# Reset and update gates of a GRU by seven block products instead of eight; the low part of the new state made by DVE in the next item

### What is the reference?

```python
h = jnp.maximum(_layernorm(x, axis=-1), 0.0)        # (32, 512, 256)
A = (adj != 0).astype(x.dtype)                      # (32, 512, 512)
for i in range(3):
    m = jnp.einsum('bnd,de->bne', h, weight[i])
    aggr = jnp.einsum('bst,bsd->btd', A, m)
    gi = aggr @ w_ih.T + b_ih                       # (.., 768): r, z, n
    gh = h @ w_hh.T + b_hh
    r = sigmoid(i_r + h_r)
    z = sigmoid(i_z + h_z)
    n = tanh(i_n + r * h_n)
    h = (1.0 - z) * n + z * h
out = x + h
```

### Which lines change?

The reset and update gates, for both halves of the nodes, are a product of a 2x2 block matrix of weights (state and aggregate by r and z) and a 2x2 block matrix of activations (state and aggregate by first and second 256 nodes): eight block products of 256 by 256 by 256. They are now made from seven (Strassen's scheme in Winograd's form). Four sums of weights are made and split once at the start (three of them for each layer). Four sums of activations (t1 to t4, tiles t_sb, 512 elements per partition each) are made in each item by DVE, their high part by ScalarE, their low part by GpSimd. A block product is twelve matmuls of 256 columns. Partial sums are copied by ScalarE from PSUM and added by DVE (u4, z2). The candidate's products keep their 512 columns and number, 24 per item. The elementwise update runs on both feature halves at once; the new state's parts are made in the next item, high by ScalarE and low by DVE. The sum of the parts of the first state goes from DVE to GpSimd, and scales are smaller so that sums fit float16.

```diff
-H_SCALE = 2.0 ** 11
-AGG_SCALE = 2.0 ** 2
+H_SCALE = 2.0 ** 3
+AGG_SCALE = 2.0
+W_SCALE = 2.0 ** 12
...
+        t_sb = sb("t_sb", [P, FORMS, DC, HN], F32)
+        t_hi = sb("t_hi", [P, FORMS, DC, HN], F16)
+        t_lo = sb("t_lo", [P, FORMS, DC, HN], F16)
+        agg_ps = bank("agg_ps", [P, DC, N], F32)
+        a_ps = bank("a_ps", [P, DC, HN], F32)
+        b_ps = bank("b_ps", [P, DC, HN], F32)
+        p_ps = bank("p_ps", [P, DC, HN], F32)
+        hn_ps = [bank(f"hn_ps{j}", [P, N], F32) for j in range(DC)]
+        in0_ps = bank("in0_ps", [P, N], F32)
+        in_ps = [in0_ps[:, :], agg_ps[:, 1, :]]
...
+            def t1_low(p, q):
+                pool.wait_ge(t1_hi_ready, items(p, q))
+                pool.tensor_tensor(t_lo[:, 0, :, :], t_sb[:, 0, :, :], t_hi[:, 0, :, :],
+                                   ALU.subtract).then_inc(t1_lo_ready, 1)
+            def t_low(p, q, k):
+                pool.wait_ge(t_hi_ready, sums(p, q, k))
+                pool.tensor_tensor(t_lo[:, k, :, :], t_sb[:, k, :, :], t_hi[:, k, :, :],
+                                   ALU.subtract).then_inc(t_lo_ready, 1)
+            def form_low(l, k):
+                pool.wait_ge(form_hi_ready, 3 * l + k + 1)
+                pool.tensor_tensor(form_lo[:, l, k, :, :], form_sb[:, k, :, :], form_hi[:, l, k, :, :],
+                                   ALU.subtract).then_inc(form_lo_ready, 1)
+            def item(p, q, first, last):
+                l = q // 2
+                for k in range(1, FORMS):
+                    t_low(p, q, k)
+                if first and q == 0:
+                    rstd(0, 1)
+                if first and q % 2 == 1 and l + 1 < LAYERS:
+                    for k in range(FORMS - 1):
+                        form_low(l + 1, k)
+                if l == 1 and not last:
+                    rstd(p + 1, q % 2)
+                if q == 0:
+                    sum_h0(p, 1, first)
+                if q == ITEMS - 1 and not last:
+                    sum_h0(p + 1, 0)
+                if q < ITEMS - 1 or not last:
+                    t1_low(*following(p, q))
+            def pair(p, first=False, last=False):
...
+            def state_hi(p, q, first):
                 l, m = q // 2, q % 2
...
+                act.wait_ge(h_new, items(p, q))
+                if l == 0 and not first:
+                    act.wait_ge(fin_turned[m], fin_turns(p - 1))
+                act.activation(hT_hi[m][(l + 1) % 2][:, :, :], hT[m][:, :, :], ACT.Copy).then_inc(h_hi_ready, 1)
+            def t1_high(p, q):
+                act.wait_ge(t1_ready, items(p, q))
+                act.activation(t_hi[:, 0, :, :], t_sb[:, 0, :, :], ACT.Copy).then_inc(t1_hi_ready, 1)
+            def t_high(p, q, k):
+                act.wait_ge(t_ready, sums(p, q, T_ORDER[k]))
+                act.activation(t_hi[:, k, :, :], t_sb[:, k, :, :], ACT.Copy).then_inc(t_hi_ready, 1)
+            def r_gate(src, t, done):
+                for j in range(DC):
+                    act.activation(r_sb[:, j, t * HN:(t + 1) * HN], src[:, j, :], ACT.Sigmoid, bias=bsum[:, j:j + 1],
+                                   scale=gate_unscale[:, 0:1]).then_inc(done, 1)
+            def z_gate(src, t, done):
...
+                if not (first and q == 0):
+                    state_hi(*before(p, q), first)
+                act.wait_ge(m1_ready, items(p, q))
+                if first and q == 0:
+                    act.wait_ge(b_covered, 1)
+                act.activation(b_ps[:, :, :], a_ps[:, :, :], ACT.Copy).then_inc(m1_copied, 1)
+                t_high(p, q, 1)
+                t_high(p, q, 2)
+                act.wait_ge(m5_ready, items(p, q))
+                act.activation(m5_sb, p_ps[:, :, :], ACT.Copy).then_inc(m5_copied, 1)
+                t_high(p, q, 3)
+                if l == LAYERS - 1 and not last:
                     act.wait_ge(ln_centered, graphs(p + 1, m))
                     ln_hi(m)
-                gates(p, q, 0, first, last)
+                if first and q % 2 == 0 and l + 1 < LAYERS:
+                    split_layer(l + 1)
+                act.wait_ge(r1_ready, items(p, q))
+                r_gate(a_ps, 0, r1_sig)
                 if first and q == 0:
                     act.wait_ge(ln_centered, 2)
                     ln_hi(1)
...
+                elif q < ITEMS - 1 or not last:
+                    t1_high(*following(p, q))
+                act.wait_ge(r2_ready, items(p, q))
+                r_gate(p_ps, 1, r2_sig)
+                act.wait_ge(z2_ready, items(p, q))
+                z_gate(z2_sb, 1, z2_sig)
+                for j in range(DC):
+                    act.wait_ge(pre_ready, halves(p, q, j))
+                    act.activation(n_sb[:, j, :], pre_sb[:, j, :], ACT.Tanh,
+                                   bias=bih_sb[:, 2 * DC + j:2 * DC + j + 1],
+                                   scale=gate_unscale[:, 0:1]).then_inc(n_tanh, 1)
+                if first and q % 2 == 1 and l + 1 < LAYERS:
+                    split_forms(l + 1)
+                act.wait_ge(z1_ready, items(p, q))
+                z_gate(b_ps, 0, z1_sig)
...
+            def t1_sum(p, q):
+                l, m = q // 2, q % 2
+                if l == 0:
+                    dve.wait_ge(h0_summed, graphs(p, m))
+                dve.tensor_tensor(t_sb[:, 0, :, :], hT[m][:, :, HN:N], hT[m][:, :, 0:HN],
+                                  ALU.subtract).then_inc(t1_ready, 1)
+            def t32_sum(p, q):
+                m = q % 2
+                dve.scalar_tensor_tensor(out=t_sb[:, 2, :, :], in0=agg_ps[:, :, HN:N], scalar=AGG_SCALE / H_SCALE,
+                                         in1=hT[m][:, :, HN:N], op0=ALU.mult, op1=ALU.subtract).then_inc(t_ready, 1)
+                dve.wait_ge(t_ready, sums(p, q, 1))
+                dve.tensor_tensor(t_sb[:, 1, :, :], t_sb[:, 2, :, :], hT[m][:, :, 0:HN],
+                                  ALU.add).then_inc(t_ready, 1)
+            def t4_sum(p, q):
+                dve.wait_ge(t_ready, sums(p, q, 2))
+                dve.scalar_tensor_tensor(out=t_sb[:, 3, :, :], in0=agg_ps[:, :, 0:HN], scalar=AGG_SCALE / H_SCALE,
+                                         in1=t_sb[:, 1, :, :], op0=ALU.mult, op1=ALU.subtract).then_inc(t_ready, 1)
+            def low_agg(p, q, j):
+                dve.scalar_tensor_tensor(out=agg_lo[:, j, :], in0=agg_ps[:, j, :], scalar=AGG_SCALE / H_SCALE,
+                                         in1=agg_hi[:, j, :], op0=ALU.mult,
+                                         op1=ALU.subtract).then_inc(agg_lo_ready, 1)
+            def state_lo(p, q):
+                l, m = q // 2, q % 2
+                dve.wait_ge(h_hi_ready, items(p, q))
+                dve.tensor_tensor(hT_lo[m][(l + 1) % 2][:, :, :], hT[m][:, :, :], hT_hi[m][(l + 1) % 2][:, :, :],
+                                  ALU.subtract).then_inc(h_lo_ready, 1)
+            def gate_n(p, q, j):
+                dve.wait_ge(hn_ready, halves(p, q, j))
+                dve.scalar_tensor_tensor(out=pre_sb[:, j, :], in0=hn_ps[j][:, :], scalar=bhn[:, j:j + 1],
+                                         in1=r_sb[:, j, :], op0=ALU.add, op1=ALU.mult).then_inc(gated, 1)
             def pre_n(p, q, j):
...
                 dve.wait_ge(in_ready, halves(p, q, j))
                 dve.wait_ge(gated, halves(p, q, j))
...
+                dve.tensor_tensor(pre_sb[:, j, :], in_ps[j], pre_sb[:, j, :], ALU.add).then_inc(pre_ready, 1)
+            def update(p, q):
                 l, m = q // 2, q % 2
...
+                dve.wait_ge(n_tanh, halves(p, q, DC - 1))
+                dve.scalar_tensor_tensor(out=dif_sb[:, :, :], in0=n_sb[:, :, :], scalar=H_SCALE, in1=hT[m][:, :, :],
+                                         op0=ALU.mult, op1=ALU.subtract).then_inc(dif_ready, 1)
+                dve.wait_ge(z2_sig, halves(p, q, DC - 1))
+                dve.wait_ge(z1_sig, halves(p, q, DC - 1))
+                dve.wait_ge(dif_ready, items(p, q))
+                dve.tensor_tensor(dif_sb[:, :, :], z_sb[:, :, :], dif_sb[:, :, :], ALU.mult).then_inc(zdif_ready, 1)
+                dve.wait_ge(zdif_ready, items(p, q))
+                if l > 0:
+                    dve.wait_ge(h_lo_ready, items(p, q - 2))
+                dve.scalar_tensor_tensor(out=hT[m][:, :, :], in0=n_sb[:, :, :], scalar=H_SCALE, in1=dif_sb[:, :, :],
+                                         op0=ALU.mult, op1=ALU.subtract).then_inc(h_new, 1)
             def item(p, q, first, last):
                 l, m = q // 2, q % 2
                 ahead = l == 1 and not last
+                start = first and q == 0
+                if not start:
+                    dve.wait_ge(t_lo_ready, sums(*before(p, q), 3))
+                dve.wait_ge(agg_hi_ready, halves(p, q, DC - 1))
+                t32_sum(p, q)
                 for j in range(DC):
...
+                    low_agg(p, q, j)
+                t4_sum(p, q)
+                if not start:
+                    state_lo(*before(p, q))
+                if start:
```

(155 more changed lines are left out.)

261 lines of the change are left out of this document (111 added, 150 removed).

### Where does the old version spend its time?

The page is one execution under the profiler, slowest core; times in us unless marked ns, Lnnn a source line. Parts: engine busy times, 40 slices in busy tenths (PEclk is TensorE's granted clock), DMA queues, the critical chain, the costliest instruction groups (busy, mean ns, idle before and its releaser), DMA issues.

```text
span 1855.2 us, 22402 instructions
## 1 busy us (share of the span) xinstructions
PE 1845.9 (99%) x8547; PEld 841.2 (45%) x8547; DVE 1220.1 (66%) x2033; ACT 700.9 (38%) x1008; POOL 33.5 (2%) x42
## 2 busy tenths in 40 slices
PE   9999999999999999999999999999999999999998
PEld 5444444444444444444444444444444444444443
DVE  7666666666666666666666666666666666666655
ACT  4343333433333343333333334333343333433333
POOL 0000000000000000000000000000000000000000
PEclk9999999999999999999999999999999999999999
DMA  5424242232423333242333422333324242241311
GB/s 166 113 46 125 57 113 68 61 108 64 117 57 83 87 79 102 59 106 61 79 102 79 102 56 69 103 78 102 79 45 122 59 110 71 56 113 36 78 46 46
DMA packets 337750, 153.16 MB, mean 83 GB/s; under 512 B 270656, under 2 KB 321088, under 8 KB 337728
## 3 DMA queue, kind: packets, MB, share of 16 engines
q1 hardware_dynamic: 337728, 152.88, 32.9%
HBM read 69.47 MB, written 16.78 MB: 46 GB/s over the span
## 4 chain that ended last, share of the span: by engine, by line
PE 99%; DVE 1%; ACT 0%; issue 0%; POOL 0%; POOLq 0%; DVEq 0%
PE agg_ps L727 9%; PE agg_ps L729 9%; PE r_ps L710 4%; PE r_ps L712 4%; PE r_ps L711 4%; PE z_ps L712 4%; PE hn_ps L702 4%; PE z_ps L701 4%; PE z_ps L710 4%; PE hn_ps L701 4%; PE r_ps L702 4%; PE z_ps L711 4%; PE in_ps L712 4%; PE in_ps L711 4%; PE r_ps L701 4%; PE z_ps L702 4%
## 5 line engine op out<-in xcount | busy, mean ns | idle before, releaser
L374 ACT ACTIVATE r_sb<-r_ps,bsum,gate_unscale 128x512 f32<-128x512 f32 x192 | 147.8, 770 | 408.5 <-PE r_ps L712 408.5
L727 PE MATMUL agg_ps<-mask,nat_hi 128*128 128x512 f16 x768 | 291.1, 379 | 0.0
L729 PE MATMUL agg_ps<-mask,nat_lo 128*128 128x512 f16 x768 | 291.1, 379 | 0.0
L505 DVE SCALAR_TENSOR_TENSOR pre_sb<-hn_ps,bhn,r_sb 128x512 f32<-128x512 f32 x192 | 144.0, 750 | 219.3 <-ACT r_sb L374 219.3
L378 ACT ACTIVATE n_sb<-pre_sb,bih_sb,gate_unscale 128x512 f32<-128x512 f32 x192 | 156.0, 813 | 331.6 <-DVE pre_sb L509 331.6
L387 ACT ACTIVATE hT_hi<-hT 128x512 f16<-128x512 f32 x190 | 119.6, 629 | 300.7 <-DVE hT L526 300.7
L531 DVE SCALAR_TENSOR_TENSOR hT_lo<-hT,hT_hi 128x512 f16<-128x512 f32 x190 | 131.6, 692 | 133.2 <-ACT hT_hi L387 133.2
L524 DVE TENSOR_TENSOR dif_sb<-z_sb,dif_sb 128x512 f32<-128x512 f32 x192 | 132.9, 692 | 87.4 <-ACT z_sb L381 77.2
L381 ACT ACTIVATE z_sb<-z_ps,bsum,gate_unscale 128x512 f32<-128x512 f32 x192 | 147.5, 768 | 84.4 <-PE z_ps L712 84.3
L509 DVE TENSOR_TENSOR pre_sb<-in_ps,pre_sb 128x512 f32<-128x512 f32 x192 | 132.8, 692 | 23.6 <-PE in_ps L712 7.1
L520 DVE TENSOR_TENSOR dif_sb<-hT,n_sb 128x512 f32<-128x512 f32 x128 | 88.3, 690 | 88.4 <-ACT n_sb L378 88.4
(11 more groups left out here) (100 smaller groups left out, 2703.2 us busy)
## 6 DMA issues: line engine op xcount, KB each, us to landing
adj_in<-adj SPq DMA_DIRECT2D x32, 1024.0 KB, 8.1
x_in<-x SPq DMA_DIRECT2D x32, 512.0 KB, 3.9
x_out<-x SPq DMA_DIRECT2D x32, 512.0 KB, 3.9
out<-x_out SPq DMA_DIRECT2D x32, 512.0 KB, 2.9
nat_hi<-hT_hi SPq DMA_TRANSPOSE x64, 3.2
nat_lo<-hT_lo SPq DMA_TRANSPOSE x64, 3.2
w_sb<-w_t SPq DMA_DIRECT2D x3, 256.0 KB, 4.8
wih_sb<-wih_t SPq DMA_DIRECT2D x2, 384.0 KB, 4.3
```

The lines of the kernel that those rows point to most:

```text
L374: act.activation(r_sb[:, j, :], r_ps[:, :], ACT.Sigmoid, bias=bsum[:, j:j + 1], scale=gate_unscale[:, 0:1]).then_inc(r_sig, 1)
L505: dve.scalar_tensor_tensor(out=pre_sb[:, j, :], in0=hn_ps[:, :], scalar=bhn[:, j:j + 1], in1=r_sb[:, j, :], op0=ALU.add, op1=ALU.mult).the ...
L727: pe.matmul(agg_ps[j][:, :], nat_hi[m][:, j, c, :], mask[m][:, c, :], start=c == 0, stop=False)
L729: mm = pe.matmul(agg_ps[j][:, :], nat_lo[m][:, j, c, :], mask[m][:, c, :], start=False, stop=c == SC - 1)
```

### What were the times without the change?

| | |
|---|---|
| time, median of 3 | 1856.37 us (1856.18 to 1857.57) |
| profiled execution | 1857.03 us, span 1855.2 us, granted clock 0.999 |
| TensorE (PE) | 1845.9 us busy, 8547 matmuls |
| VectorE (DVE) | 1220.1 us busy, 66% |
| ScalarE (ACT) | 700.9 us busy, 38% |
| GpSimd (POOL) | 33.5 us busy, 42 instructions |
| chain that ended last | PE 99%, DVE 1% |

### What happened to the run time?

Slower: a run takes 8.8% more time than it did.

The changed kernel takes 2019.97 us (2018.73 to 2020.43, 4 runs) against 1856.88 us (1856.18 to 1857.57, 4 runs): a ratio of 1.0877, 95% interval 1.0858 to 1.0896. It is 163 us slower. The forecast was slower, 1872 us, and its range ended at 1945.

The account below looks back on a forecast made before the run. TensorE, busy 99%, bounds the kernel before; the change leaves DVE little room. 96 items of 19.1 us with GpSimd's hold-up make 1834 us, plus 33 for start and end and 5 to 10 more start: 1872 us, range 1800 to 1945.

Parts of the forecast that it names:

- a half-width matmul takes half the time: TensorE's gate products: six of 88 matmuls per item go, leaving 17.7 us of 19.0 if 256 columns cost half.
- DVE's passes without any hold-up: Item paced by DVE's round trips with TensorE, GpSimd not interfering: 18.5 us, 1776 us over all items.
- The strongest way to the other side: GpSimd doesn't hold DVE up, items stay 18.5 us, 1818 us in all; faster was given 0.38.
- the hold-up: GpSimd's four passes per item and DVE's exclude each other on SBUF; half a pass lost makes an item 19.1 us.
- its lower bound of 1.0 us: Each of GpSimd's four passes per item was put at at least 1.0 us by its nearest profile row.
- The start: Before the steady items: some 5 to 10 us more, on top of 33 us for start and end.

### Why was the prediction right in direction and far too small?

**The main cause.** GpSimd's new passes and DVE's passes on SBUF keep each other waiting, right where DVE has its side work (output, mask, low part of the layernorm) ahead of u4, a partial sum for which TensorE waits. With GpSimd's three low-part passes and its sum of the first state's parts cut to 2 elements, all else kept, the kernel took 1806.65 us instead of 2019.97: 213 us, more than the whole loss of 163 us against the kernel before. The low-part passes alone are 149.5 us of it (1870.44 us with them short), the sum, cut after them, the other 63.8. Cutting them short also takes away direct waits for GpSimd, but those are the smaller part: DVE's idle time for the sum falls from 24.5 us to 0.6, TensorE's for a low part only from 9.0 to 8.4, while the busy time of DVE's unchanged passes falls by 165.5 us, from 1627.4 to 1461.9. With both short the mask is back from 2115 to 1223 ns, the layernorm's low part (nat_lo) from 2110 to 1217, the output (x_out) from 1609 and 1121 to 686 and 688, TensorE's wait for u4 falls from 180.4 to 20.9 us and the granted clock rises from 0.967 to 0.994. The Trainium skill, "SBUF — State Buffer", section "SBUF: two separate sides", says that a GpSimd operation and a DVE operation with two SBUF inputs or in a two-port mode exclude each other for a whole instruction. The traces agree: nat_lo and x_out (two inputs from SBUF) and the mask (one input, but 2048 elements in the 1.22 us that other passes need for 1024) were lengthened, while the statistics (406 ns) and the passes with one input from PSUM (682 ns) were not. One nat_lo of 1.21 us took 3.14 beside a sum on GpSimd and ended 1.08 us after it, as it would if it had to wait for the whole of it.

**That a half-width matmul takes half the time, so that the gates' saved matmuls are worth 1.3 us per item.** Right. Matmuls of 256 columns come every 0.109 us against 0.216 for 512, and the two items of a pair without output or mask passes take 17.80 and 17.99 us against 18.99 before.

**That DVE's passes without any hold-up would make an item 18.5 us.** Near, a little too high: with GpSimd's long passes gone the mean of a pair's items is 108.8 / 6 = 18.1 us. The strongest way to the other side was this kernel without the hold-up, forecast at 1818 us, and that measured 1806.65 us. So the direction of the forecast hung on the hold-up alone, and the hold-up is what made the kernel slower: the direction was right for the reason given.

**The term that failed: that the hold-up costs half a pass, 0.6 us per item.** It measured 2.35 us per item (122.9 less 108.8 us per pair, over 6). Over 96 items that is some 168 us more than forecast; the item without hold-up was 0.4 us too long, which takes back some 36, and the start some 19 too short (24 us, below, against 5). Together they make about the 148 us between forecast and measurement. Three things were mis-sized in the term. First, DVE doesn't lose half a pass once. In the worst item, the first of a pair, GpSimd runs three low-part passes and then the sum of the first state's parts (2.56 us), DVE runs four output passes, and DVE's four take 6.25 us instead of 2.5. Second, a GpSimd pass was priced at its lower bound of 1.0 us from a pass over 4 elements; over 512 it is 1.16 us where nothing holds it up, and the sum, over 1024, takes 2.1 to 3.1, where DVE had made it in 1.22 before. This sum, in two items of six, wasn't counted at all. The Trainium skill, "GPSIMD Engine Reference", section "Performance versus the Vector engine", gives 4497 ns for an addition over 2048 elements, an estimated 1.12 us for 512, near the measured 1.16; it would have priced the pass better. Third, the chance that the wait lowers TensorE's clock was left out.

**What the clock adds.** After the waits of 4.65 and 2.59 us the granted clock is 0.50, and the next 15 matmuls, a block product and a quarter, run at 0.213 us each. With matmuls in the waits of the first and fifth item, the fifth fell from 22.15 to 20.57 us, 1.6, and the first, where the item ahead of it kept the full clock, from 24.28 to 22.80, 1.5. Two such items in a pair make about 3 of the 14.1 us that the hold-up costs a pair. TensorE's wait for u4 is the greater part: 180.4 less 20.9 us, or 10.6 per pair. The lower clock comes from the wait, and goes with it. Filling only two of four waits gave back 14 us of the time in all, because the lower clock then followed the other two in most pairs.

**Amount or place.** That DVE has too much work in all was the rival. The same passes on the same engines, with output, mask and low part behind u4 instead of ahead of it, took 1877.36 us, 142.6 less. So what counted most was where DVE's long passes met GpSimd's, not their number. Even so the kernel stays 1.1% over the one before: TensorE then waits 73.4 us for z2, another partial sum that DVE makes, in part because DVE stands idle for 61.5 us until GpSimd's sum of the first state's parts is there. The new order doesn't repair that: the sum, some 2.1 us long in that run, starts only when GpSimd's three low-part passes are done.

**The start.** It was put at 5 to 10 us more. In the changed kernel the seventh item's z2 starts at 187.33 us, and in the one before the second addition into pre_sb of the seventh item, a later step of an item, at 154.43. Six items at 20.5 instead of 19.0 us explain 9 of those 33 us; some 24 are start and first pair, where the forecast had 5 to 10; its sum for 1872 us takes 5 of them, and that for 1818 us takes 9. No run took apart the weight sums, their splits and the first items' waits, so what in them costs this stays open.

What also stays open is how the two engines share in a stream of passes: who goes first when both are ready was not measured by itself.

### What carries over to other kernels?

Work that is moved to GpSimd isn't free if it reads SBUF beside DVE passes that do too: look at which passes will run at the same moment, count each of them whole, and ask which one the bounding engine waits for. Put what the bounding engine waits for ahead of the side work, and check with passes cut to a few elements what the neighbour costs. Arithmetic saved on the bounding engine is only kept if the engines that prepare its inputs have room at the place, and an average busy share (DVE 66% before) doesn't show that.

### What did the runs show of the hardware?

- A DVE pass over 1024 elements with two SBUF inputs took 1.21 us alone and 3.14 us beside a GpSimd sum of 2.94 us.
- Matmuls of 256 columns with a new weight load each kept full pace: 0.109 us per matmul, with weight loads of 98 ns.
- The lower clock after idle time is not tied to the length of one wait: waits of 2.53 and 2.19 us kept the full clock in the changed kernel, and waits of 2.54 and 2.20 us at the same two places were followed by the lower one when the waits of two other items were filled.
- With 45 more matmuls in the loop's body than the changed kernel (28 more had no such effect), TensorE stood still twice after each of the loop's 13 jumps back, for 2.44 and 2.32 us in the one shown, 59.5 us in all 26, and the instruction queue moved 2.23 MB instead of 0.29. The Trainium skill, "Runtime: NRT & Kernel Launch", section "Instruction fetch mechanics", says that an engine's instructions are held in a small store filled in blocks, and that a jump to a block outside it has to wait for the fetch. That the longer body no longer stayed in the store fits these two numbers, but was not tried by itself.
